# Front of an attention block reordered: narrower modulation matmuls, and weight splits and hT passes on other engines or at other places

### Which function is being tuned?

```python
mod = (_silu(L0_c) @ L0_wmod).reshape(L0_c.shape[0], 6, 1, -1)
sa, ca, ga, sb, cb, gb = (mod[:, i] for i in range(6))
ga = (2 * (ga >= 0) - 1) * jnp.maximum(jnp.abs(ga), 0.25)
gb = (2 * (gb >= 0) - 1) * jnp.maximum(jnp.abs(gb), 0.25)
h = _layernorm(x) * (1 + ca) + sa          # x: (2, 2048, 256)
x = x + ga * _L0_attn_ref(h, W_qkv, b_qkv, W_proj, b_proj)   # 16 heads of 16
h = _layernorm(x) * (1 + cb) + sb
x = x + gb * _L0_ffn_ref(h, ...)           # base + shared + top 2 of 6 routed
```

### Which lines change?

The modulation matmuls write two columns in place of 128 (all columns of `silub` are equal). The splits of the key and query weights move from GpSimd to VectorE, behind `shift_scale`. GpSimd's split of the value weights waits for the third normalisation, and all that follows the loop for the fourth. ScalarE writes the two halves of group 2's hT_hi around the splits of the weights, and its whole copy of group 0 before the keys of group 1.

```diff
@@ gpsimd
             for i, (_, n) in enumerate(LN_SLOTS):
                 rstd_of(i, n)
-                if i == 1:
-                    for w in SPLIT[:2]:
-                        weights_rest(w)
                 if i == 2:
+                    pool.wait_ge(xhat_done, 3)
                     weights_rest(SPLIT[2])
+            pool.wait_ge(xhat_done, LN_FIRST)
             hT_rest(1)
@@ scalar
-            def hT_part(g):
-                for k in range(HALVES):
+            def hT_part(g, ks=range(HALVES)):
+                for k in ks:
                     act.wait_ge(hT_full, HALVES * GROUPS.index(g) + k + 1)
...
+            act.wait_ge(modT_done, 1)
+            hT_part(2, [0])
             act.wait_ge(ld_qk, 32)
             weights_hi(1)
+            hT_part(2, [1])
             weights_hi(0)
-            act.wait_ge(modT_done, 1)
-            hT_part(2)
             hT_whole(2)
...
             hT_part(0)
-            keys_out(1)
             for k in range(HALVES):
                 act.wait_ge(hT_done[k], 2)
             hT_whole(0)
+            keys_out(1)
             values_out(2, 0)
@@ vector
+            def weights_rest(n):
+                dve.wait_ge(whi_done, SPLIT.index(n) + 1)
+                at = slice(n * D, (n + 1) * D)
+                v.tensor_tensor(wqkv_lo[:, :, at], wqkv_sb[:, :, at], wqkv_hi[:, :, at], ALU.subtract)\
+                    .then_inc(wlo_done, 1)
...
             shift_scale()
+            weights_rest(1)
+            weights_rest(0)
             stats_slots(2)
@@ tensor, shift_scale
-                            ins = t_.matmul(pM[:, at:at + P], wmod_sb[:, k, col:col + P], silub[:, k, :],
+                            ins = t_.matmul(pM[:, at:at + 2], wmod_sb[:, k, col:col + P], silub[:, k, 0:2],
                                             start=(k == 0), stop=(k == HALVES - 1))
```

### What does the profiler show before the change?

How to read it: one execution, slowest core, us unless ns; L and a number is a source line. 1 busy time by engine, 2 the same in 40 slices (tenths; PEclk the granted TensorE clock), 3 DMA queues, 4 the chain that set the end, 5 groups by cost and what they waited for, 6 DMA issues and landing times.

```text
span 96.3 us, 1271 instructions; the slowest of 8 cores (93.5 to 96.3 us)
## 1 busy us (share of the span) xinstructions
PE 72.9 (76%) x440; PEld 54.4 (56%) x440; DVE 78.3 (81%) x162; ACT 27.1 (28%) x52; POOL 52.6 (55%) x57
## 2 busy tenths in 40 slices
PE   5931989959609999851399998753778999898980
PEld 1301978658508975320157897531546799677850
DVE  1407339699999999999999499999999995878960
ACT  5000089258007925100022274000020002426210
POOL 4032177907980696999200968799999007450000
PEclk9999589999997599999755899999555589999999
DMA  1879899983000000000000010010000000000023
GB/s 31 156 175 286 247 306 285 320 207 77 24 0 0 0 0 0 0 0 0 0 0 7 13 24 4 2 24 15 0 3 0 7 0 0 0 0 0 0 109 109
DMA packets 6557, 5.85 MB, mean 61 GB/s; under 512 B 2831, under 2 KB 5400, under 8 KB 6552
## 3 DMA queue, kind: packets, MB, share of 16 engines
q1 hardware_dynamic: 6552, 5.79, 22.3%
HBM read 5.06 MB, written 0.52 MB: 58 GB/s over the span
## 4 chain that ended last, share of the span: by engine, by line
DVE 53%; PE 16%; DMA 10%; issue 6%; ACT 4%; POOL 3%; SPq 3%; POOLq 1%; DVEq 0%
DVE prod L696 18%; DVE prod L651 12%; DMA xs<-in_x 10%; DVE xhat L554 8%; PE pO L925 4%; DVE bn L545 4%; PE pS L947 3%; POOL rstd L316 2%; DVE hT_lo L579 2%; PE pO L1018 2%; ACT hT_hi L419 2%; DVE hT L571 1%; PE pO L1031 1%; ACT hT L425 1%; DVE wmodT_sb L616 1%
## 5 line engine op out<-in xcount | busy, mean ns | idle before, releaser
L976 PE MATMUL pO<-circ_sb,prod 128*128 128x128 f32 x66 | 11.9, 324 | 5.5 <-DVE prod L696 5.2
L696 DVE TENSOR_TENSOR prod<-probs_at_key,vals 128x512 f32<-128x512 f32 x14 | 15.8, 1193 | 0.0
L360 POOL TENSOR_TENSOR prod<-probs,vals 128x512 f32<-128x512 f32 x8 | 10.5, 1326 | 8.4 <-ACT vals L454 7.9
L651 DVE TENSOR_TENSOR prod<-queriesT,keys_own 128x512 f32<-128x512 f32 x14 | 15.1, 1142 | 0.0
L976 PEld LDWEIGHTS pO<-circ_sb,prod 128*128 128x128 f32 x66 | 8.7, 165 | 8.7 <-DVE prod L696 6.9
L353 POOL TENSOR_TENSOR prod<-queriesT,keys_back 128x512 f32<-128x512 f32 (+1 forms) x6 | 9.5, 1584 | 4.4 <-ACT keys_back L412 4.4
L947 PE MATMUL pS<-prod,sel_sb 128*32 128x256 f32 x96 | 7.7, 447 | 5.1 <-DVE prod L651 4.9
L315 POOL TENSOR_TENSOR vareps<-mv,lnc 128x2 f32<-128x2 f32 (+2 forms) x7 | 1.9, 273 | 17.3 <-DVE mv L548 14.3
L554 DVE TENSOR_SCALAR xhat<-xs,mv,rstd 128x256 f32<-128x256 f32 x12 | 9.0, 803 | 1.5 <-POOL rstd L316 1.5
L925 PE MATMUL pO<-wqkv_hi,hT_hi 128*128 128x256 f32 x24 | 8.4, 349 | 0.0
L925 PE MATMUL pO<-wqkv_lo,hT_hi 128*128 128x256 f32 x24 | 7.9, 328 | 0.0
(11 more groups left out here) (134 smaller groups left out, 162.1 us busy)
## 6 DMA issues: line engine op xcount, KB each, us to landing
xs<-in_x SPq DMA_DIRECT2D x2, 512.0 KB, 10.5
wmodT_sb<-in_wmodT SPq DMA_DIRECT2D x1, 1024.0 KB, 13.0
xs<-in_x SPq DMA_DIRECT2D x2, 256.0 KB, 4.3
wmod_sb<-in_wmod SPq DMA_DIRECT2D x1, 512.0 KB, 7.0
wqkv_sb<-in_wqkv SPq DMA_DIRECT2D x1, 512.0 KB, 7.5
wqkv_sb<-in_wqkv SPq DMA_DIRECT2D x1, 256.0 KB, 9.7
wproj_sb<-in_wproj SPq DMA_DIRECT2D x1, 256.0 KB
wbase_sb<-in_wbase SPq DMA_DIRECT2D x1, 256.0 KB
```

What stands on the lines that cost most here:

```text
L360: g_.tensor_tensor(prod[h][k][:, :].rearrange("p (a d) -> p a d", d=DH), probs[h][:, k, :].unsqueeze(2).broadcast_to([P, PH, DH]), values_ ...
L651: v.tensor_tensor(prod[h][k][:, :].rearrange("p (a t) -> p a t", a=HALVES), queriesT[:, :, h * PW:(h + 1) * PW], keys, ALU.mult).then_inc( ...
L696: v.tensor_tensor(prod[h][k][:, :].rearrange("p (a d) -> p a d", d=DH), pr.unsqueeze(2).broadcast_to([P, PH, DH]), values_at(h, k), ALU.mult)\
L976: ins = t_.matmul(pW[i][:, (m * n + t) * P:(m * n + t + 1) * P], prod[h][k][:, at:at + P], place, start=(k == PV_ORDER[h][0] and t == 0 an ...
```

### How long did it take before?

| what | us |
|---|---|
| time, median of 3 runs (97.34 to 98.04) | 97.89 |
| span of the profiled execution, slowest core | 96.3 |
| TensorE busy (76%) | 72.9 |
| VectorE busy (81%) | 78.3 |
| ScalarE busy (28%) | 27.1 |
| GpSimd busy (55%) | 52.6 |
| VectorE, line 651, 14 products of queries and keys | 15.1 |
| VectorE, line 554, 12 normalisations of the front | 9.0 |
| TensorE, line 849, 16 modulation matmuls of 128 columns | 3.5 |
| share of VectorE in the chain that ended last | 53% |

### What was predicted before the run?

It took VectorE to bound the kernel up to the second half's products, slowed by GpSimd on SBUF. Terms -0.9 - 3.7 + 3.7 + 1.1 gave about +0.2 us, less 0.5 to 1: likeliest 97.6 us, range 96.2 to 98.9.

### Faster or slower?

Run time went up by 2.3%.

The change makes the kernel slower: 100.16 us median (99.68 to 101.87, 4 runs) against 97.75 us (97.34 to 98.04, 4 runs) beside it. The ratio is 1.0231, with a 95% interval of 1.0159 to 1.0303. The chip has a faster and a slower state, whatever the kernel: medians in this document are over all executions, ratios and mean spans over those in the faster one. The profiled execution spans 98.2 us on its slowest core, core 4.

What follows compares the result with a forecast made beforehand.

Steps and rivals of the forecast that it cites:

- The statistics start up to 1.1 us late: Third slots, VectorE: the second added weight split ends near 15.0 us, so statistics that began at 13.94 start up to 1.1 late.
- The modulation matmuls end some 1.5 us earlier: Front, TensorE: the modulation matmuls, 3.5 us in the page, should end some 1.5 us earlier.
- The third normalisation saves 0.9 us, the fourth 3.7: VectorE's normalisations, without GpSimd beside them, fall to 1.46 us: from 2.34 at the third, from 5.20 at the fourth.
- The 3.7 us are given back in the first six products: GpSimd's four operations move onto VectorE's first six products; four to five lose 0.8 us each, 3.2 to 4 in all.
- GpSimd's later products still end before VectorE's, so their cost stays: Second half's products: GpSimd's later ones come earlier but end before VectorE's in either case, so their cost is unchanged.
- The earlier start of hT gives back 0.5 to 1 us: Front: hT's earlier start, with the smoother front, may give back 0.5 to 1 us.

### Why was the prediction wrong?

The terms of the prediction added up to +0.2 us, and with 0.5 to 1 us taken off for an earlier hT it named 97.6 us in a range of 96.2 to 98.9, with a change of less than 1% as the likeliest outcome. The measured time is 100.16 us, 2.3% above the kernel before.

The main cause is the move of the key and query weight splits onto VectorE, ahead of the statistics of the third slots, together with ScalarE's new order around them. Done alone in the kernel before, this part made it 2.7% slower (101.04 against 97.97 us, interval 2.0% to 3.5%); taken back out of the changed kernel it left 99.05 us. VectorE works through a fixed list. With the splits at the head of it, it waited 2.0 to 2.1 and 0.5 us for ScalarE's rounded weights, which stand behind parts of hT, which wait for the transposes. The statistics behind, whose x had landed, could not start. What is shown is the cost of this part as a whole. Of its two halves only one was tested: with ScalarE's new order kept and the statistics put ahead of VectorE's splits, the mean span of the cores fell from 96.9 to 96.1 us, where the kernel before has 94.9, and the time (100.0 us) did not fall clear of its interval. Splits at the head of VectorE's list with ScalarE's old order, in which both weights were rounded by 13.2 us in place of 15.1 and 16.2 (core 0), were not run.

Step by step:

- *The statistics start up to 1.1 us late.* This is the term that failed. They started 3.2 us late (13.2 to 16.4 us, means over the cores) in the changed kernel, and 2.7 us with this part alone. The step had the right mechanism, splits that wait for ScalarE's weights behind its hT parts, but too small a size: it counted with a second split ending near 15.0 us, which ended at 16.4 in the mean (16.96 on core 0). In the sum this miss is 2.1 us of the 2.6 between 97.6 and 100.16, by count and not by a run.
- *The modulation matmuls end some 1.5 us earlier.* No row carried this figure, and they did not. Sixteen of two columns took 3.54 us where sixteen of 128 took 3.55 (core 0), 3.4 and 3.6 in the mean over the cores. The transposes behind took 1.95 us on every core in place of 1.04 to 1.91. ScalarE's first hT part, which heads the queue of the splits, so started only 0.2 us earlier (13.3 in place of 13.5 us, means); 1.5 us would be most of what the step above missed, by this count. As a cause of the loss the width falls all the same: back at 128 columns the changed kernel took 100.06 us.
- *The third normalisation saves 0.9 us, the fourth 3.7.* Both right: 1.39 us each.
- *The 3.7 us are given back in the first six products.* They were given back for the greater part, but not there. The products were not slowed at all (3.70 us). They had started first, and GpSimd's two hT rests waited for them: 6.39 us in place of 2.59. VectorE, whose own rests stand behind a wait for GpSimd's, then stood still for 1.15 us. It had started the products 1.8 us early and started its rests only 0.2 us early, and it lost 1.5 us more by the first softmax (next step). With the hold as the only change to the kernel before, it waited 4.34 us before its own rests (core 0), which began at 33.3 us in the mean in place of 32.9, and the kernel took 99.12 us, 1.0% more than before.
- *GpSimd's later products still end before VectorE's, so their cost stays.* Wrong. They ended at 50.4 us in place of 46.1 (means over the cores), behind VectorE's own, and lay beside its modulation sums as well, which on core 0 took 1.49 us in place of 0.41, three times. From the second half's first product to the first softmax VectorE needed 12.3 us on every core before, and 12.3 to 14.5 us after, 13.4 in the mean (on core 0, at 12.3, GpSimd paused 2.28 us for keys). So VectorE, level with the kernel before at its rests, was 1.3 us late at the first softmax.
- *The earlier start of hT gives back 0.5 to 1 us.* ScalarE's first hT part began 0.2 us earlier (13.3 in place of 13.5 us, means over the cores), its second only behind a rounding of weights, and nothing of it shows in VectorE's times.

So the hold of GpSimd until the fourth normalisation does not undo the late front, and is not the main cause either: without it the changed kernel took 101.0 us. In the kernel before it costs 1.0%; behind the late front it may help, but the intervals overlap. With the splits taken back out of the changed kernel, the 1.2% that remain are about what the hold costs alone; that the narrow matmuls have a share in them was not tested.

In two stretches the rows show that who starts first keeps its speed and the other one is held up. Where GpSimd's rests started 0.07 us ahead of the normalisation, the normalisation took 5.20 us and the rests 2.58; where VectorE's products started 0.16 us ahead of the rests, the products took 3.70 and the rests 6.39. The Trainium skill, "SBUF — State Buffer", section "Who interferes with whom", says so: "Issue order, not op shape, decides who blocks." The traces agree, with those four numbers. The same section says of VectorE's two-port modes that whoever issues first gets the shared pair for the whole instruction. With these products the traces show more: the first GpSimd rest, which came in behind, took 4.99 us (26.74 to 31.73 on core 0, where it takes 1.29 unhindered), about 3.7 us longer, as long as VectorE's six products one after the other and not as one of them. It is not the only case: in the second half's products of the kernel before, both engines were slowed, VectorE to 1.43 us a product from 0.62 and GpSimd to 1.71 from 1.29.

On the clock the granted clock of core 0 reads 0.50, the lower level of 1.2 GHz, from 8 to 18 us after the change, while before it read 0.50 in 10 to 12 us, 0.78 in 12 to 14 and 1.00 from 14 us on. In 14 to 16 us it reads 0.93 to 1.00 on all eight cores of the kernel before, and 0.50 to 0.68 on six of the changed kernel. Ahead of that the changed kernel streamed two columns for each weight load, the kernel before 128. The Trainium skill, "TensorE: Matmul & The Clock Gate", Part 1, ties the clock to how busy the array has been; the rows agree in direction. On cores 2 and 3 of the changed kernel the record reads 1.00 from 8 to 22 us although their transposes took the same 1.95 us, so the durations were taken as the measure here.

### What carries over to other kernels?

Work that is moved to an engine with idle time goes into a place in its list, and everything behind that place waits for the newcomer's inputs: compare when these inputs are ready with when the next entry's are, and put the newcomer behind what is ready already. Keeping one engine away from another's stretch saves time only if nobody waits for what was held back; follow its result to its consumers before the saving is counted. A narrower matmul saves little where the weight loads take as long as the matmuls: here sixteen loads are busy for 3.5 us, and sixteen matmuls took 3.5 us with two columns as with 128.

### What did the runs show that was not expected?

- Of two engines on SBUF the late comer can be held up for a whole queue: 6.39 us in place of 2.59 for GpSimd's two rests behind 3.70 us of VectorE's products. Yet in the second half's products both move on at reduced speed, VectorE at 1.43 us each, where one alone takes 0.62. When it is the one and when the other stays open.
- A matmul of two columns took about as long as one of 128: 3.54 against 3.55 us for sixteen with float32 weights on core 0, and 3.4 against 3.6 in the mean over the cores. The eight transposes behind the narrow ones took 1.95 us on each of the eight cores, behind the wide ones of the kernel before 1.04 to 1.91.
- The kernel with the hold alone is 1.0% slower, yet its profiled execution ends 0.5 us earlier in the mean over the cores. It was the shortest of seven: over all of them the mean span of the cores is 95.3 us against 94.9 before, and the slowest core's 96.6 against 95.7. Beside the mean the spread grew, and the time is that of the slowest core; which waits make up the 0.4 to 0.5 us in the mean stays open.
